# Rotary embedding of q and k: half-head swap by copies between SBUF rows in place of a product with a rotation matrix

**Profiler page.** One profiled execution on the slowest core, in us unless ns is written; L12 is line 12 of the kernel. 1 busy time (PEld: TensorE's weight loads), 2 busy tenths in 40 slices (PEclk: granted clock), 3 DMA queues, 4 the chain that ended last, 5 costly groups with the idle time before them and its releaser, 6 DMA issues.

```text
span 787.5 us, 10543 instructions
## 1 busy us (share of the span) xinstructions
PE 767.0 (97%) x3796; PEld 640.0 (81%) x3796; DVE 495.6 (63%) x717; ACT 419.3 (53%) x700; POOL 322.3 (41%) x251
## 2 busy tenths in 40 slices
PE   8999999999999999999999989999999999999988
PEld 6787888888888888777887779998878888888866
DVE  6424443555446453898875897873444798998942
ACT  3635545555555544667515566652222578787830
POOL 2475445466445743599321329958002000000002
PEclk9999999999999999999999989999999999999999
DMA  7752322233223311461211050020005799999923
GB/s 268 236 151 81 107 94 94 81 107 107 84 83 102 107 54 55 161 234 34 107 43 65 1 214 1 1 87 22 1 1 213 295 349 387 380 374 379 361 88 111
DMA packets 25907, 112.65 MB, mean 143 GB/s; under 512 B 3456, under 2 KB 4736, under 8 KB 18432
## 3 DMA queue, kind: packets, MB, share of 16 engines
q1 hardware_dynamic: 24032, 105.69, 37.8%
q0 software_dynamic: 1824, 6.29, 2.2%
HBM read 105.68 MB, written 6.29 MB: 142 GB/s over the span
## 4 chain that ended last, share of the span: by engine, by line
PE 94%; DVE 2%; DMA 2%; ACT 1%; issue 1%; DVEq 0%; ACTq 0%
PE banks L311 12%; PE banks L313 12%; PE banks L312 12%; PE banks L507 8%; PE banks L450 7%; PE banks L509 7%; PE banks L508 7%; PE banks L452 7%; PE banks L451 7%; PE banks L1192 5%; PE banks L1173 2%; PE banks L1148 1%; PE banks L1149 1%; DMA piece<-in_pieces 1%; PE banks L1132 1%; PE banks L1694 1%
## 5 line engine op out<-in xcount | busy, mean ns | idle before, releaser
L776 DVE TENSOR_TENSOR partial_max<-partial_max,banks 128x512 f32<-128x512 f32 x60 | 41.2, 687 | 145.4 <-PE banks L452 145.3
L704 POOL TENSOR_TENSOR ctxT_lo<-ctxT,ctxT_hi 128x512 fp32r<-128x512 f32 x64 | 82.6, 1292 | 86.9 <-ACT ctxT_hi L586 77.5
L1018 DVE TENSOR_TENSOR piece_lo<-piece,piece_hi 128x2048 fp32r<-128x2048 f32 x48 | 108.5, 2285 | 13.5 <-ACT piece_hi L1008 13.3
L704 POOL TENSOR_TENSOR ctx_lo<-ctx,ctx_hi 128x512 fp32r<-128x512 f32 x64 | 84.4, 1319 | 74.7 <-ACT ctx_hi L590 74.5
L1008 ACT ACTIVATE piece_hi<-piece 128x2048 fp32r<-128x2048 f32 x48 | 91.8, 1919 | 23.9 <-DMA piece<-in_pieces 23.7
L450 PE MATMUL banks<-g_hi,ctxT_hi 128*128 128x512 f32 x256 | 100.0, 391 | 2.5 <-ACT scoresT L599 1.9
L507 PE MATMUL banks<-probsT_hi,ctx_hi 128*128 128x512 f32 x256 | 100.8, 394 | 0.6 <-issue 0.5
L509 PE MATMUL banks<-probsT_lo,ctx_hi 128*128 128x512 f32 x256 | 99.7, 390 | 0.0
L452 PE MATMUL banks<-g_lo,ctxT_hi 128*128 128x512 f32 x256 | 99.7, 389 | 0.0
L508 PE MATMUL banks<-probsT_hi,ctx_lo 128*128 128x512 f32 x256 | 99.6, 389 | 0.0
L451 PE MATMUL banks<-g_hi,ctxT_lo 128*128 128x512 f32 x256 | 99.6, 389 | 0.0
(11 more groups left out here) (246 smaller groups left out, 1772.7 us busy)
## 6 DMA issues: line engine op xcount, KB each, us to landing
piece<-in_pieces SPq DMA_DIRECT2D x54, 1024.0 KB, 7.3
ctxT<-in_ctxT SPq DMA_DIRECT2D x32, 512.0 KB, 3.6
ctx<-in_ctx SPq DMA_DIRECT2D x32, 512.0 KB, 3.2
w_qv<-in_W_qv SPq DMA_DIRECT2D x4, 1024.0 KB, 5.5
sorted_rows<-blank SPq DMA_DIRECT2D x8, 256.0 KB, 4.5
w_q<-in_Wq SPq DMA_DIRECT2D x1, 2048.0 KB, 7.6
w_o<-in_Wo SPq DMA_DIRECT2D x1, 2048.0 KB, 8.7
sorted_tokens<-sorted_rows POOLq DMA_DIRECT2D x2, 1024.0 KB, 7.9
```

The source lines that it names most:

```text
L704: return pool.tensor_tensor(out, raw, hi.bitcast(F32), ALU.subtract)
L1018: eng.tensor_tensor(lo[:, :, :], raw[:, :, :], hi[:, :, :].bitcast(F32), ALU.subtract).then_inc(self.lo_made[n % self.SLOTS], 1)
```

**Timings so far.**

- time, median of 3: 788.63 us (787.88 to 789.03)
- profiled execution: 789.27 us, span 787.5 us, granted clock 0.993
- TensorE (PE) busy: 767.0 us (97%)
- VectorE (DVE) busy: 495.6 us (63%)
- ScalarE (ACT) busy: 419.3 us (53%)
- GpSimd (POOL) busy: 322.3 us (41%)
- chain that ended last: PE 94%, DVE 2%, DMA 2%, ACT 1%, issue 1%
- line of the rotation (L1132) on that chain: 1%

**Task.**

```python
def _rotary(t):                       # cos, sin: [tokens, 64], each half the same
    x1, x2 = (t[..., :d // 2], t[..., d // 2:])
    t_rot = jnp.concatenate([-x2, x1], axis=-1)
    return t * cos + t_rot * sin

q = (x @ Wq + bq).reshape(b, s, NQ, D)
k = (x @ Wk + bk).reshape(b, s, NKV, D)
v = (x @ Wv + bv).reshape(b, s, NKV, D)
q = _rotary(q)
k = _rotary(k)
qg = q.reshape(b, s, NKV, g, D)
logits = jnp.einsum('bqhgd,bkhd->bhgqk', qg, k) * scale
logits = jnp.where(causal, logits, jnp.float32(-1e+30))
w = jax.nn.softmax(logits, axis=-1)
out = jnp.einsum('bhgqk,bkhd->bqhgd', w, v).reshape(b, s, NQ * D)
return out @ Wo + bo
```

**Patch.** The matrix of the rotation leaves the constants, and its sign goes into the table of sines. After the bias of a tile, SyncE issues four copies of 32 rows (64 KB each) from the biased tile into the tile of sines, so that the halves of each head change places; VectorE multiplies the sines in place, now from SBUF where it read PSUM. The biased and the swapped tiles have three buffers each, where both had two. TensorE's rotations and its waits for the sine products go. The semaphores of the high parts of q and k become one.

```diff
-    c[i[first] + HD // 2, C_ROT + i[first]] = -1.0
-    c[i[~first] - HD // 2, C_ROT + i[~first]] = 1.0
...
-    c[:, C_SIN:C_SIN + N] = np.sin(angle)
+    c[:, C_SIN:C_SIN + N] = np.where(first, -1.0, 1.0)[:, None] * np.sin(angle)
...
-        self.qb = [at(f"q_biased{s}", 82 + 2 * s, [P, N]) for s in range(2)]
+        self.qb = [at(f"q_biased{s}", kb, [P, N]) for s, kb in enumerate((82, 84, 94))]
...
-        self.qs = [at(f"q_sin{s}", 90 + 2 * s, [P, N]) for s in range(2)]
+        self.qs = [at(f"q_sin{s}", kb, [P, N]) for s, kb in enumerate((90, 92, 96))]
...
+    def swapped(eng, j):
+
+        eng.wait_ge(turned_half[j % 2], 64 * (j // 2 + 1))
...
     def sync_program(sp):
...
+        for j in range(len(tiles)):
+            sp.wait_ge(biased, j + 1)
+            if j >= 3:
+                sp.wait_ge(summed, j - 2)
+            for row in range(0, P, HD // 2):
+                there = row + HD // 2 if row % HD == 0 else row - HD // 2
+                sp.dma_start(m.qs[j % 3][row:row + HD // 2, :], m.qb[j % 3][there:there + HD // 2, :]).then_inc(turned_half[j % 2], 16)
         sp.wait_ge(projected, len(tiles))
...
     def tensor_program(pe):
-        def rotate(j):
-            pe.wait_ge(biased, j + 1)
-            if j >= 7:
-                pe.wait_ge(sined, j)
-            elif j >= 2:
-                pe.wait_ge(sined, j - 1)
-            pe.matmul(ps[:, rot_bank(j), :], m.const(C_ROT, P), m.qb[j % 2][:, :], start=True, stop=True).then_inc(rotated, 1)
...
-                pe.wait_ge(sined, 6)
-            elif u == 2:
-                pe.wait_ge(sined, len(tiles))
...
-            if j:
-                rotate(j - 1)
...
-        rotate(len(tiles) - 1)
...
             act.wait_ge(projected, j + 1)
-            if j >= 2:
-                act.wait_ge(rotated, j - 1)
-                act.wait_ge(cosed, j - 1)
+            if j >= 3:
+                swapped(act, j - 3)
+                act.wait_ge(cosed, j - 2)
...
         def rotary(j):
             b = j % 2
-            dve.wait_ge(rotated, j + 1)
-            if j >= 2:
-                dve.wait_ge(summed, j - 1)
-            dve.tensor_tensor(m.qs[b][:, :], ps[:, rot_bank(j), :], m.const(C_SIN, N), ALU.mult).then_inc(sined, 1)
+            swapped(dve, j)
+            dve.tensor_tensor(m.qs[j % 3][:, :], m.qs[j % 3][:, :], m.const(C_SIN, N), ALU.mult).then_inc(sined, 1)
             dve.wait_ge(cosed, j + 1)
             dve.wait_ge(sined, j + 1)
-            dve.tensor_tensor(m.qc[b][:, :], m.qc[b][:, :], m.qs[b][:, :], ALU.add).then_inc(summed, 1)
+            dve.tensor_tensor(m.qc[b][:, :], m.qc[b][:, :], m.qs[j % 3][:, :], ALU.add).then_inc(summed, 1)
```

More of the change, by code:

```diff
@@ L46 @@
 C_HEAD = P + 2
-C_ROT, C_MASK, C_TRI, C_ONES, C_IOTA = (C_HEAD + k * P for k in range(5))
-C_COS = C_HEAD + 5 * P
+C_MASK, C_TRI, C_ONES, C_IOTA = (C_HEAD + k * P for k in range(4))
+C_COS = C_HEAD + 4 * P
 C_SIN = C_COS + N
@@ L1032, in self_attention @@
     ln = s.ln2 = Norm(m, sem, "ln2", True, True, [4, 5, 6, 7])
-    projected, biased, rotated, cosed, sined, summed, q_hi, k_hi, split_done = (sem(x) for x in (
-        "projected", "q_biased_made", "q_rotated", "q_cosed", "q_sined", "rotary_made", "q_hi_made", "k_hi_made",
-        "qk_lo_made"))
+    projected, biased, cosed, sined, summed, qk_hi, split_done = (sem(x) for x in (
+        "projected", "q_biased_made", "q_cosed", "q_sined", "rotary_made", "qk_hi_made", "qk_lo_made"))
+    turned_half = [sem(f"q_halves_swapped{k}") for k in range(2)]
     v_ps, v_made, v_pad = sem("v_projected"), sem("v_made"), sem("v_padded")
@@ L1044, in self_attention @@
     wo_loaded, wo_hi, wo_lo = sem("wo_loaded"), sem("wo_hi_made"), sem("wo_lo_made")
-    PROJ_BANK, ROT_BANK, V_BANK = 2, 6, 4
+    PROJ_BANK, V_BANK = 2, 4
+    K_HI = 2 * 4
     ps = m.ps
@@ L1067, in value_bank @@
         return 7 if u < 2 else 6 + u % 2
-    def rot_bank(j):
-        return ROT_BANK + j % 2 if j < 6 else ROT_BANK
+    def swapped(eng, j):
+        eng.wait_ge(turned_half[j % 2], 64 * (j // 2 + 1))
     def head_place(u, k):
@@ L1107, in gpsimd_program @@
                 pool.wait_ge(split_done, j - 1)
-            pool.tensor_tensor(m.qc[j % 2][:, :], m.qb[j % 2][:, :], m.const(C_COS, N), ALU.mult).then_inc(cosed, 1)
+            pool.tensor_tensor(m.qc[j % 2][:, :], m.qb[j % 3][:, :], m.const(C_COS, N), ALU.mult).then_inc(cosed, 1)
             if j == NT - 1:
@@ L1278, in bias @@
             scale = 1.0 if kind == "k" else ATT_SCALE
-            act.activation(m.qb[j % 2][:, :], ps[:, PROJ_BANK + j % 2, :], ACT.Identity, bias=m.wT[:, col:col + 1],
+            act.activation(m.qb[j % 3][:, :], ps[:, PROJ_BANK + j % 2, :], ACT.Identity, bias=m.wT[:, col:col + 1],
                            scale=scale).then_inc(biased, 1)
@@ L1289, in split_hi @@
                 if kind == "q":
-                    act.activation(m.q2[own, 2 * c + i, :], src[own, :], ACT.Copy).then_inc(q_hi, 1)
+                    act.activation(m.q2[own, 2 * c + i, :], src[own, :], ACT.Copy).then_inc(qk_hi, 1)
                 else:
-                    act.activation(m.k2h[own, 2 * c + i, :], src[own, :], ACT.Copy).then_inc(k_hi, 1)
-                    act.activation(m.k2h[other, 2 * c + i, :], src[own, :], ACT.Copy).then_inc(k_hi, 1)
+                    act.activation(m.k2h[own, 2 * c + i, :], src[own, :], ACT.Copy).then_inc(qk_hi, 1)
+                    act.activation(m.k2h[other, 2 * c + i, :], src[own, :], ACT.Copy).then_inc(qk_hi, 1)
         s.ln1.scalar_keep(act, NT - 2)
@@ L1386, in split_lo @@
                 if kind == "q":
-                    dve.wait_ge(q_hi, 2 * (j - 2) + i + 1)
+                    dve.wait_ge(qk_hi, K_HI + 2 * (j - 2) + i + 1)
                     last = dve.tensor_tensor(m.q2[other, 2 * c + i, :], src[own, :],
@@ L1390, in split_lo @@
                 else:
-                    dve.wait_ge(k_hi, 4 * j + 2 * i + 2)
+                    dve.wait_ge(qk_hi, 4 * j + 2 * i + 2)
                     hi = m.k2h[own, 2 * c + i, :].bitcast(F32)
```

**Predicted.** VectorE was taken to pace the stage from the sixth tile's sine: starting 4.2 us earlier (3.4 from rotations, 0.8 from bias to sine) plus about 0.8 us less idle gave 5 us, hence 783.6 us, range 780.5 to 787.5.

**Effect.** The edit hardly moved the run time (+0.27%).

| | before | after |
|---|---|---|
| time, median of 12 runs each | 788.70 us | 790.06 us |
| ratio to before, 95% interval | | 1.0027 [1.0014, 1.0039] |
| profiled execution | 789.27 us, span 787.5 us | 792.42 us, span 790.6 us |
| TensorE busy, 416 to 470.7 us | 50.88 us | 43.89 us |
| VectorE busy, 416 to 470.7 us | 43.04 us | 43.98 us |

The change made the kernel slower by 0.27%, about 2.1 us by the ratio (the two medians differ by 1.36 us), where it was forecast to be 5 us faster.

The account below looks back on a forecast made before the run.

Parts of the forecast that it names:

- TensorE is relieved of about 8.5 us: Attention's first tiles: ten rotations of about 0.85 us each leave TensorE, 8.5 us, not all of which reaches the end.
- VectorE paces the stage from the sixth tile on: From 442.40 us VectorE, busy 25.62 of 28.3 us against TensorE's 24.48, sets the pace; its earlier start counts.
- the sixth tile's bias would start 3.4 us earlier: Sixth tile: four rotations lie ahead of its bias; without them it starts about 3.4 us earlier than 437.95 us.
- The estimate of 3.6 us from bias to sine: Sixth tile: 0.69 us bias, some tenths for issues, 2.0 us landing; 3.6 us, 0.8 less than before.
- some tenths for the four issues: Swap of each tile: issuing its four copies was put at some tenths of a us within the 3.6 us.
- the store: A profiled store of 256 KB that took 2.0 us to land, used to price the landing of the swap's copies.
- Its load stays the same: Full stretch from 442.40 us: VectorE's sines, sums, low parts, masks and maxima keep their load, 25.62 us busy of 28.3.
- the gain of the stage is carried to the end: From 470.7 us TensorE is busy 29.03 of 29.3 us, so the 5 us shift reaches the end.
- The slower way that the prediction named: Copies take say 6 us per tile, VectorE and ScalarE stall, TensorE's clock falls: about 793 us; slower was given 0.10.

**Why the prediction was wrong.**

The main cause: leaving the rotations out with nothing in their place is worth 7.7 us (ratio to the time before 0.9902 with rotations and copies both left out and the sine product still reading PSUM), and what was put in their place costs about 9.9 us. By the traces, at the end of the attention (538.91 us before), 5.9 us are won and 7.0 lost again. That cost has two parts. The larger one is the copies: four in a row put a tile's sine 4.5 us or more behind its bias, and in the loop of the first tiles every engine passes this on: leaving the copies out of the change, with the sine still reading SBUF, saved 4.4 us (0.9971 against 1.0027). The other is the sine product, which now has both inputs in SBUF and hardly overlaps GpSimd's cosine product: giving it a PSUM input, with all copies kept, saved 3.0 us (0.9989 against 1.0027). Taken out alone they save 4.4 and 3.0 us, together 9.9. Perhaps they partly hide behind each other, as an engine that waits for a copy is not held up by a longer product; but the difference of 2.5 us is within the noise of the four ratios, and at the end of the attention it is 1.0 us (3.7 and 2.3 alone, 7.0 together).

Point by point:

- That TensorE is relieved of about 8.5 us was right in size. From 416 to 470.7 us it was busy 6.99 us less, and over the span 4.5 us less by the page of the profile, although some of its products took longer at the lower clock.
- That VectorE paces the stage from the sixth tile on held: it stayed busy 26 of 28.3 us while TensorE's busy time there fell from 24.48 to 20.54 us.
- That the sixth tile's bias would start 3.4 us earlier, as four rotations lie ahead of it, failed: it started 0.92 us later. The sum took TensorE's order alone for what leads to that bias. With rotations and copies both left out it did start 3.37 us earlier; with the copies, the way goes from the first bias through the copies, the first sum, ScalarE's high parts and the third bias (at 425.16 us where it had been at 422.85), and TensorE waited 2.1 us for VectorE's tile of v. Behind that wait its granted clock fell from 1.00 to 0.54, and 15 products took 3.75 us in place of 2.27. With the third bias taken ahead of ScalarE's high parts this wait and the lower clock stayed, and the sixth bias came only 0.14 us earlier.
- The estimate of 3.6 us from bias to sine, with "some tenths for the four issues", is the term that was mis-sized. Issuing took 0.6 us a copy, so the fourth began 1.9 us after the first, and the first tile's sine came 4.61 us after its bias began, the sixth's 4.53, and the second's, behind eight copies in a row, 5.70. With one copy in place of four (three quarters of the swap left out) it was 2.73 us for the first tile, and the kernel took 786.88 us (0.9966): below the time before and inside the forecast range, though not at its middle. The landing itself, 2.0 us, was forecast right from the store.
- "Its load stays the same", said of VectorE, failed. The operation and its size stayed, but the place of one input changed. Ten sine products took 9.25 us where they had taken 6.88 us, summed from the timeline; those that met GpSimd took 1.16 to 1.42 us, the others 0.68 or 0.69. I had the row that gives 0.69 us for a product with one input in PSUM and read it as the price of the operation. The diff said that the input moves to SBUF, and this was not priced at all.
- That the gain of the stage is carried to the end, as TensorE is full from 470.7 us on, held as far as the end of the attention: with rotations and copies both left out the work was 5.9 us ahead there. Behind it the single traces differ by up to 4.7 us, with the granted clock of the last stage (below).
- The slower way that the prediction named was the right one in kind, copies that issue and land late, in-order engines stalled behind them and TensorE's clock falling in the gap; it supposed 6 us for the copies where 3.9 were measured, and was given 0.10.

The Trainium skill states the second part. Its page "SBUF — State Buffer" has in the section "Who interferes with whom": "A DVE instruction with two SBUF inputs contends with a GpSimd instruction that reads SBUF", and it calls this contention "an exclusive lock". The trace agrees in both orders, to within 0.14 us: VectorE's 0.69 us became 1.42, ending 0.55 us behind a GpSimd product that had begun first, and GpSimd's 1.09 became 1.53, ending 0.96 us behind a VectorE product that had begun first.

On the first part the Trainium skill's page "DMA: Bandwidth & Descriptors", in "Issuing engines are not separate DMA queues", calls the time to initiate a DMA usually small relative to the DMA itself. Here it was 0.59 us (median of 40) beside 2.0 us to landing, and four in a row doubled the latency; the measurement decides.

At the end of the attention the change is 1.07 us late, but its profiled execution ends 3.1 us late (span 790.6 for 787.5 us), and by the ratio of all runs it is 2.1 us slower. From that point to the end the single traces take 248.6 us before, 250.6 after, and 246.0 to 249.6 in the six other kernels, whose feed-forward stage is the same. The granted clock goes with that: TensorE waits there for its last weights, and behind the wait it has the lower clock in some of the traces. The stretch around that wait, before and then after the change (PEclk is the granted clock):

```profile
core 0: us, PE busy (x) PEld busy (x) DVE busy (x) ACT busy (x) POOL busy (x), PEclk, DMA share, GB/s
740.00:775.00 35.00, 31.61 (x137) 25.73 (x136) 17.28 (x12) 13.46 (x13) 5.20 (x6) 0.95 0.43 156
740.00:775.00 35.00, 31.37 (x132) 25.29 (x131) 19.60 (x13) 15.80 (x14) 3.20 (x4) 0.90 0.42 158
```

In this stretch the granted clock was 1.00 in the four traces that take 246.0 to 246.4 us to the end, 0.95 in the two that take 248.5 and 248.6, and 0.90 in the two that take 249.6 and 250.6.

What stays open: whether the change makes that lower clock more frequent. Seven of its 12 runs had a mean granted clock of 0.989 or 0.991, and none of the 40 runs of the kernel before that were made beside the other kernels was below 0.993; the lower clock at 428 us makes about 0.002 of that, by an estimate from its row (0.54 for 3.75 of 790 us). In the last stage a wait of 3.0 us went without the lower clock in one trace, and one of 2.8 us with it in another. Whether the copies could be issued in fewer instructions or from two engines, with the full swap, was not tried.

**What to carry to other kernels.**

When a product on a busy engine is replaced by copies, price the way from its producer to its consumer, the issue of each copy included, and follow it round the loop of the first tiles, where nothing hides it, before counting the busy time that goes. The engine that is relieved may only wait longer, and here its clock fell behind the wait. A product of unchanged size has a new price when an input moves from PSUM to SBUF and GpSimd reads SBUF at the same time: look at what GpSimd does in those microseconds. Three copies issued ahead of a fourth cost more here (3.09 us at the end of the attention) than the landing of one (0.65 us).

**What the runs showed of the hardware that was not expected.**

- SyncE was held 0.51 to 1.14 us by each copy (median 0.59); the landing of 1.9 to 2.7 us counts from the start of that copy's issue, so a lone copy of 64 KB was in use 2.0 us after SyncE took it up.
- VectorE's product of 128 by 512 with both inputs in SBUF took up to 1.42 us beside a GpSimd product in the change, and up to 1.54 us in the kernel before with only that input moved; with one input in PSUM it took 0.68 to 0.69 us beside the same GpSimd product.
- After 2.1 us of waiting at 428 us TensorE's granted clock stood at 0.54 over the next 3.75 us, which made 15 products take 3.75 us in place of 2.27; from 416 to 437 us the kernels with one copy or none, and the kernel before, kept 1.00.
